# Attention and experts: key table rows leave PSUM by VectorE, and each normalisation runs one step later

### What does this kernel compute?

```python
x = L0_attn_x                        # 2 x 2048 x 256, float32
xn = layernorm(x)
# attention in segments of 128 rows, 16 heads of 64, with 16 learned keys/values per head in front
h = rmsnorm(xn) * gamma
q, k, v = split(h @ w_qkv, 3)        # 256 -> 3 * 1024
sim = q @ concat(pm_k, k).T * 64**-0.5      # 128 x 144 per segment and head, causal
attn = softmax(sim) @ concat(pm_v, v)
a = attn @ w_out                     # 1024 -> 256
# experts: product keys, 8 heads, 64 x 64 keys, best 8 of 8 x 8
xr = rmsnorm(xn) * norm_w
s1, i1 = top_k(sim1(xr), 8); s2, i2 = top_k(sim2(xr), 8)
fs, pk = top_k(s1 + s2 (8 x 8), 8);  fi = (i1 * 64 + i2)[pk]
hidden = gelu(xr . expert_down[fi]) * relu(fs)
out = x + a + sum(hidden * expert_up[fi])
```

### What was edited?

ScalarE's `empty_tab` becomes two `tensor_copy` of VectorE. The first table is emptied in step 1 behind the maxima of step 2, the second in step 5 behind `normed` and `rows_max`. `normalise(0)`, `(1)` and `(2)` move from the end of steps 2, 4 and 6 to the start of steps 3, 5 and 7, ahead of the maxima there. `normalise(3)` stays. The counts of the two semaphores for emptied banks follow from `USES`.

```diff
@@ -266,8 +266,8 @@
 
             USES = ([(f"qk{m}", "A") for m in range(4)] + [("wo1", "D")]
                     + [(f"qk{m}", "A") for m in range(4, 8)] + [(f"v{m}", "A") for m in range(4)]
-                    + [("tab0", "A"), ("pm0", "D"), ("sc0", "A"), ("sc1", "A"), ("pm1", "D"), ("sc2", "A"),
-                       ("sc3", "A"), ("tab1", "A"), ("pm2", "D"), ("oT0", "D"), ("oT1", "D"), ("zT0", "D"), ("zT1", "D"),
+                    + [("tab0", "D"), ("pm0", "D"), ("sc0", "A"), ("sc1", "A"), ("pm1", "D"), ("sc2", "A"),
+                       ("sc3", "A"), ("tab1", "D"), ("pm2", "D"), ("oT0", "D"), ("oT1", "D"), ("zT0", "D"), ("zT1", "D"),
                        ("pm3", "D"), ("wo0", "D")])
             NU = len(USES)
             UI = {name: n for n, (name, _) in enumerate(USES)}
@@ -513,15 +513,6 @@
                         empty(i, f"sc{m}", sc[:, m // 2, (m % 2) * BANK:(m % 2 + 1) * BANK], bank(f"sc{m}")[:],
                               scale=undo[:, 1:2])
 
-                    def empty_tab(w):
-                        if not first:
-                            act.wait_ge(st_tab[w], 16 * i)
-                        act.wait_ge(aux_full, NU * i + UI[f"tab{w}"] + 1)
-                        src = bank(f"tab{w}")[:, 0:3 * P].rearrange("p (a g e q) -> p a g e q", a=3, e=2, q=8)
-                        act.activation(tabT[0:64, w].rearrange("p a (g q) -> p a g q", q=8), src[0:64, :, :, 0], ACT.Copy)
-                        act.activation(tabT[64:128, w].rearrange("p a (g q) -> p a g q", q=8), src[64:128, :, :, 1],
-                                       ACT.Copy).then_inc(aux_act, 1)
-
                     def exps(n):
                         act.wait_ge(max_done, NG * i + n + 1)
                         if n % 2 == 0 and (n >= 4 or not first):
@@ -558,11 +549,8 @@
                             empty_v(2)
                             exps(1)
                         elif 2 <= n < 6:
-                            if n == 2:
-                                empty_tab(0)
                             empty_sc(n - 2)
                         elif n == 6:
-                            empty_tab(1)
                             for m in range(2):
                                 act.wait_ge(aux_full, NU * i + UI[f"oT{m}"] + 1)
                                 act.activation(oT_half(m), bank(f"oT{m}")[:].rearrange("p (c t) -> p c t", c=4),
@@ -803,6 +791,15 @@
                     return [lambda: tops(0), lambda: tops(8), pairs, lambda: topis(0), lambda: topis(8), bests,
                             scale, bestis, ranks, lookup, found, keys_found, table]
 
+                def empty_tab(i, w, first):
+                    if not first:
+                        dve.wait_ge(st_tab[w], 16 * i)
+                    dve.wait_ge(aux_full, NU * i + UI[f"tab{w}"] + 1)
+                    src = bank(f"tab{w}")[:, 0:3 * P].rearrange("p (a g e q) -> p a g e q", a=3, e=2, q=8)
+                    dve.tensor_copy(tabT[0:64, w].rearrange("p a (g q) -> p a g q", q=8), src[0:64, :, :, 0])
+                    dve.tensor_copy(tabT[64:128, w].rearrange("p a (g q) -> p a g q", q=8),
+                                    src[64:128, :, :, 1]).then_inc(aux_dve, 1)
+
                 def oT_lo(b, count, m, done):
 
                     dve.wait_ge(oT_hi, count)
@@ -872,8 +869,12 @@
                     for n in range(NG):
                         if n == 3:
                             dve.wait_ge(ln_bn, W * i + 2 * W)
+                        if n % 2 == 1 and n > 1:
+                            normalise((n - 3) // 2)
                         if n + 1 < NG:
                             maxima(n + 1)
+                        if n == 1:
+                            empty_tab(i, 0, first)
                         if n == 3:
                             aggregate()
                         if n == 7:
@@ -887,8 +888,6 @@
                         if n == 6:
                             for m in range(2):
                                 oT_lo(bank(f"oT{m}")[:].rearrange("p (c t) -> p c t", c=4), 4 * i + 1 + m, m, aux_dve)
-                        if n >= 2 and n % 2 == 0:
-                            normalise(n // 2 - 1)
                         for piece in share[n][-1:]:
                             piece()
                         if n == 2:
@@ -896,6 +895,7 @@
                         if n == 5:
                             normed(i + 1)
                             rows_max(i)
+                            empty_tab(i, 1, first)
                     empty_pm(3)
                     dve.wait_ge(tab_ready, W * i + W)
                     dve.memset(spare[:], 0.0)
```

### What does the profiler show before the change?

How to read it: one execution, slowest core, us unless ns; L and a number is a source line. 1 busy time by engine, 2 the same in 40 slices (tenths; PEclk the granted TensorE clock), 3 DMA queues, 4 the chain that set the end, 5 groups by cost and what they waited for, 6 DMA issues and landing times. The chain is left out here.

```text
span 1800.4 us, 45937 instructions
## 1 busy us (share of the span) xinstructions
PE 1676.4 (93%) x16962; PEld 1411.2 (78%) x16962; DVE 1449.3 (80%) x4582; ACT 869.6 (48%) x2190; POOL 125.9 (7%) x240
## 2 busy tenths in 40 slices
PE   6899999999999999999946699999999999999999
PEld 5677777777777777777745588889888888898888
DVE  5487877887877787877885888888898888888896
ACT  2755556655556655556616244444444434444442
POOL 1000000000000000000009000000000000000000
PEclk9999999999999999999968799999999999999999
DMA  5011110011110011100500000000000000000000
GB/s 191 11 33 40 37 39 25 18 37 39 37 37 18 28 37 39 37 32 19 220 27 11 7 24 17 14 14 22 22 22 22 22 20 18 11 16 22 22 22 12
DMA packets 47253, 60.41 MB, mean 34 GB/s; under 512 B 5744, under 2 KB 38512, under 8 KB 46704
## 3 DMA queue, kind: packets, MB, share of 16 engines
q1 hardware_dynamic: 47216, 59.92, 10.2%
HBM read 43.98 MB, written 15.93 MB: 33 GB/s over the span
## 5 line engine op out<-in xcount | busy, mean ns | idle before, releaser
L1388 ACT ACTIVATE tok_h<-early 128x512 f16<-128x512 f32 x256 | 161.3, 630 | 307.2 <-DVE early L1512 306.8
L301 PE MATMUL ups<-upw_h,tok_l 128*128 128x256 f16 x1024 | 280.5, 274 | 20.9 <-DVE tok_l L1520 20.9
L302 PE MATMUL ups<-upw_l,tok_h 128*128 128x256 f16 x1024 | 280.2, 274 | 0.0
L303 PE MATMUL ups<-upw_h,tok_h 128*128 128x256 f16 x1024 | 280.2, 274 | 0.0
L302 PE MATMUL dps<-zb,wd_h 128*128 128x256 f16 x1024 | 279.1, 273 | 0.0
L301 PE MATMUL dps<-zb,wd_l 128*128 128x256 f16 x1024 | 279.1, 273 | 0.0
L303 PE MATMUL dps<-zb,wd_h 128*128 128x256 f16 x1024 | 279.1, 273 | 0.0
L1377 ACT ACTIVATE early<-dps,undo_d 128x512 f32<-128x512 f32 x256 | 176.0, 687 | 179.8 <-PE dps L303 178.4
L1512 DVE SCALAR_TENSOR_TENSOR early<-cps,g_s,early 128x512 f32<-128x512 f32 x256 | 189.5, 746 | 82.0 <-ACT early L1377 50.6
L532 ACT ACTIVATE prob<-sim,negmax 128x144 f32<-128x144 f32 x512 | 188.7, 391 | 38.4 <-DVE negmax L841 38.4
L1520 DVE TENSOR_TENSOR tok_l<-early,tok_h 128x512 f16<-128x512 f32 x256 | 174.6, 682 | 3.6
(11 more groups left out here) (216 smaller groups left out, 3742.1 us busy)
## 6 DMA issues: line engine op xcount, KB each, us to landing
xin<-in_L_attn_x SPq DMA_DIRECT2D x17, 256.0 KB, 3.6
z_scratch<-zhl SPq DMA_DIRECT2D x16, 256.0 KB, 2.0
share<-in_L_ffn_expert_down SPq DMA_DIRECT2D x16, 256.0 KB, 2.8
share<-in_L_ffn_expert_up SPq DMA_DIRECT2D x16, 256.0 KB, 3.0
xres<-in_L_attn_x SPq DMA_DIRECT2D x16, 256.0 KB, 2.7
out<-y SPq DMA_DIRECT2D x32, 128.0 KB, 1.7
early<-in_L_ffn_expert_down SPq DMA_DIRECT2D x1, 4096.0 KB, 12.5
rows<-in_L_ffn_expert_up SPq DMA_DIRECT2D x1, 4096.0 KB, 22.9
```

The source lines that it names most:

```text
L301: pe.matmul(outp, wl, xh, start=first, stop=False)
L302: pe.matmul(outp, wh, xl, start=False, stop=False)
L303: return pe.matmul(outp, wh, xh, start=False, stop=last)
L1388: act.activation(tok_piece(tok_h, n), tok_piece(g, n), ACT.Copy).then_inc(tok_hi, 1)
```

### What were the times without the change?

| | |
|---|---|
| time, median of 3 runs | 1801.17 us (1800.94 to 1801.49) |
| the profiled execution's own time | 1802.19 us |
| its span | 1800.4 us |
| mean granted clock of TensorE | 0.981 |
| TensorE busy | 1676.4 us (93%) |
| VectorE busy | 1449.3 us (80%) |
| ScalarE busy | 869.6 us (48%) |
| GpSimd busy | 125.9 us (7%) |

### Faster or slower?

Change in run time: -1.2%.

| | before | after |
|---|---|---|
| time, median | 1801.06 us (4 runs, 1800.09 to 1801.49) | 1779.33 us (4 runs, 1777.71 to 1780.55) |
| ratio | | 0.9879, 95% interval 0.9865 to 0.9894 |
| profiled execution's own time, span | 1802.19 us, 1800.4 us | 1779.38 us, 1777.7 us |
| granted clock | 0.981 | 0.981 |
| one block, first expert score to the next block's | 54.30 us | 52.80 us |

The account below looks back on a forecast made before the run. TensorE was taken to bound the attention stage; 0.94 + 0.2 + 0.3 = 1.4 us a block, times 16 blocks, is 22 us, giving 1779 us, range 1771 to 1790. The expert stage was taken as untouched.

Parts of the forecast that it names:

- The first copy: Ahead of the first expert score: TensorE's 0.94 us wait for ScalarE's copy of the key table goes in full.
- What the copy costs VectorE: Behind VectorE's maxima: two copies at an estimated 0.33 us each, as on ScalarE; its next maxima start some 0.5 us late.
- The second copy: Before the transposes of o: 0.2 of the 0.75 us counted, since the second o transpose also needs pm2's bank.
- The normalisation: Moved work fills VectorE's 3.43 us wait; ScalarE's 0.84 us idle goes, giving TensorE some 0.2 us of transpose waits.
- The end of the block: Shorter ScalarE work near the block's end gives perhaps 0.1 us.
- The way it could have gone slower: First normalisation holds up the next values product by over 1.4 us a block; with 2 us about 1811 us; slower 0.03.
- the normalisation's place carries the gain: Rival in the follow-ups: copies alone 1793 us or more, normalisations alone about 1785 us; no chance stated.
- relief of ScalarE carries it: Rival in a follow-up: gain is 1.3 us of copies a block off ScalarE; early ScalarE copy 1796 to 1803 us.

### Why was the prediction right, and which of its steps were off?

**The main cause.** TensorE bounds the attention stage, and all its filling work shares two PSUM banks: a use starts when the use two places before it has been emptied. ScalarE emptied the first key table only behind the exponentials of its step, and TensorE stood still each block until it had. With the copy moved to VectorE, where it runs right behind the maxima of the step before, the stretch of TensorE from the sim ahead of it to the first expert score shrank from 1.70 to 0.70 us. This 1.00 us is two thirds of the 1.50 us by which a block became shorter, there are sixteen blocks, and the kernel went from 1801.1 to 1779.3 us. What mattered was when the bank came free, not which engine did it: with ScalarE itself making this one copy ahead of those exponentials, and nothing else changed, the kernel took 1785.96 us against 1801.82 us, and the block fell by the same 1.00 us.

The Trainium skill, Perfetto Trace Analysis, Optimization Strategy, says that the same gap repeating on the engine that should be saturated can mean too little PSUM or SBUF for the next tile. By that rule the trace agrees: 0.9 us ahead of the first score thirteen times in a 660 us window before, each released by the emptying of a shared bank, and none after. Here it went without another bank, by emptying the one there was sooner.

**The first copy: forecast 0.94 us, measured 1.00 us.** The forecast took the idle time on TensorE's row as gained in full, since VectorE could be done with the table before the sim ahead of the score ended. It was (the table was out at 328.44 us and the sim ended at 329.95 us), and nothing else held the matmul.

**What the copy costs VectorE: forecast 0.33 us for each half as on ScalarE, measured 0.35 and 0.36 us.** VectorE was busy 24.9 us more in all, and no stretch of TensorE became longer by it: VectorE had waits to spend, and its wait for the finished product of the values fell from 50.7 to 17.7 us in the window of 660 us with both edits. By the formulas in the Trainium skill, VectorE: DVE Perf Modes, The TRN2 errata, 192 elements from PSUM to SBUF are an estimated 325 ns on VectorE and 303 ns on ScalarE. The traces put both 7 to 11% higher, at 349 to 361 ns and 326 to 330 ns, and agree with the order.

**The second copy: forecast 0.2 of the 0.75 us, measured 0.13 us.** The reason given was that the second half of the o transposes also needs the bank of pm2, the third transpose of the learned keys' probabilities, which VectorE empties only behind the last maxima. That was right. The o transposes start 0.82 us earlier against the last sim, and 0.69 us of it is lost again between their start and the next transposes (0.93 us before, 1.62 us after), where the changed kernel waits 0.47 us for that bank in each block. With VectorE emptying pm2's bank ahead of the maxima, the kernel took 1770.93 us and the block 0.49 us less. Even there the distance is 1.11 us and not 0.93 us, since the second half's weight load still waits 0.21 us. Taking the idle time of 0.75 us at face value would have given 10 us too much over sixteen blocks.

**The normalisation: forecast some 0.2 us, measured 0.30 us.** The mechanism was named: VectorE waited 3.4 us for a finished product with the index search queued behind it, so the next maxima came 2.6 us behind their sim. After the change they come 0.54 us behind it (forecast about 0.2 us: the moved normalisation of 0.69 us now runs just ahead of them). ScalarE's 0.84 us wait went, and about a third of it reached TensorE. But the term was put down to transposes of probabilities alone, and that step was incomplete. Of the 0.30 us between the third and fourth score, 0.10 us lies ahead of the transposes (1.40 to 1.30 us from the score's start), 0.06 us between them and the values product, and 0.14 us ahead of the low-part product behind that (0.95 to 0.81 us). That product reads VectorE's low part of the second transpose of the learned keys' probabilities, pm1: in the trace before the change this ended at 348.42 us and the matmul started at 348.47 us. The forecast did not see this second way, by which a late VectorE reaches TensorE directly. Nor is the wait of 0.2 us that the forecast listed for the transposes the one that went. That one stands at 358.96 us of the trace before, behind the transposes of z near the block's end, and keeps its 2.5 us in the window of 660 us with the normalisations moved alone; what went, at 347.02 us, had shown only as 0.43 us ahead of a weight load. So the forecast's size, 0.2 us against 0.16 us for the transposes, was in part luck. With the normalisations moved alone the kernel took 1796.98 us against 1801.82 us.

**The end of the block: forecast 0.1 us, measured 0.05 us.** It came from the copies that left ScalarE, as forecast: the distance from the transposes of z to those of the probabilities is 0.81 us before, 0.76 us with both copies on VectorE and the normalisations where they were, and 0.80 us with the normalisations moved alone.

**Numbers that were off.** The block was given as 51.5 us. That was about the length of the stretch whose waits were listed; the period is 54.3 us. The attention stage was said to end at about 850 us; its last products with w_out run to 920 us. Neither did harm, since the terms were idle times per block and the number of blocks is fixed by the code. The terms add up to 1.44 us, which is 23 us over sixteen blocks; rounding made it 22 us. That this matched the measured 21.7 us was partly luck: 1.44 against 1.50 us a block is low, the first block gained 0.3 us less than the others, and 1.1 us of the 22.8 us between the two profiled executions is that the one before took longer than its median.

**The way it could have gone slower** was, by the forecast, that the first normalisation, now behind the search and the moments, holds up the next values product. It did not come: it ended at 334.95 and the product started at 336.01, 1.06 us to spare (0.6 us forecast). No kernel was run that closes this margin.

**Rivals.** That the normalisation's place carries the gain is excluded by the two halves run alone: the copies alone took 1782.87 us, the normalisations alone 1796.98 us against 1801.82 us before. That relief of ScalarE carries it is excluded for the first copy by the run in which ScalarE makes it itself, only earlier, at 1785.96 us. The second copy was not run by itself, nor made earlier by ScalarE. Its 0.13 us is read from the traces: from the last sim to the transposes behind those of o it is 2.31 us with both copies on VectorE, with or without the moved normalisations, and 2.43 to 2.44 us in the kernel before, with the normalisations moved alone and with ScalarE's early first copy. With the 0.05 us at the block's end this gives the 0.19 us between the blocks of the copies alone (53.11 us) and of ScalarE's early copy (53.30 us) within 0.01 us.

### What carries over to other kernels?

Where the bound engine waits for a buffer to come free, price the wait by that engine's own idle time, then look for the next resource that the same instruction, or the rest of its group, needs; that one often allows only part of it (0.13 of 0.75 us here). Ask first whether the emptying operation can simply run earlier in its own engine's order: here a copy of two halves of 0.33 us stood in ScalarE's order behind some 1.5 us of exponentials that were not urgent. When a slack engine waits for a late result with independent work queued behind it, put that work in front, and count only what reaches the bound engine (0.30 us here, where another engine's wait of 0.84 us went).

### What did the runs show that was not expected?

The two edits hardly interact, although both change VectorE's order in neighbouring steps: 1.19 and 0.35 us a block alone, 1.50 us together. And VectorE, 83% busy after the change, took 24.9 us more of work with no loss on TensorE, while moving one of its operations of 0.28 us, the one that empties pm2's bank, ahead of one of 0.76 us gave 0.49 us a block.
